# Output projection of eight token tiles moved among the attention's last exponentials, and one group's key loads moved behind a chain of divisors

**Trace summary.** The page is one execution under the profiler, slowest core; times in us unless marked ns, Lnnn a source line. Parts: engine busy times, 40 slices in busy tenths (PEclk is TensorE's granted clock), DMA queues, the critical chain, the costliest instruction groups (busy, mean ns, idle before and its releaser), DMA issues. The chain is left out here.

```text
span 905.2 us, 16683 instructions
## 1 busy us (share of the span) xinstructions
PE 830.5 (92%) x4934; PEld 449.4 (50%) x4935; DVE 645.3 (71%) x1472; ACT 468.8 (52%) x883; POOL 437.1 (48%) x720
## 2 busy tenths in 40 slices
PE   5978699999988999999999998989999989999993
PEld 3533133334533444444444432138644769888982
DVE  5587988898867888888788888437547336555648
ACT  2643154556654666666565666754313046555547
POOL 3422045603652433653435446531578848878820
PEclk9997698999998999999999999989999989999997
DMA  9654772210272121272211222325852235555566
GB/s 328 212 129 137 207 142 89 89 46 25 81 128 71 49 61 56 80 127 71 70 38 38 55 60 76 93 65 188 302 166 88 88 117 164 157 154 159 158 255 246
DMA packets 70182, 110.05 MB, mean 122 GB/s; under 512 B 16662, under 2 KB 49942, under 8 KB 69590
## 3 DMA queue, kind: packets, MB, share of 16 engines
q1 hardware_dynamic: 49430, 54.04, 22.9%
q0 software_dynamic: 16000, 45.70, 14.7%
q10 hardware_dynamic: 4672, 9.34, 3.4%
HBM read 62.53 MB, written 46.22 MB: 120 GB/s over the span
## 5 line engine op out<-in xcount | busy, mean ns | idle before, releaser
L1275 DVE TENSOR_REDUCE part_max<-ps_row 128x1 f32<-128x512 f32 (+3 forms) x560 | 353.6, 670 | 71.1 <-PE ps_row L1429 38.7
L1139 ACT ACTIVATE probs<-ps_st 128x1024 f32<-128x1024 f32 (+3 forms) x320 | 278.2, 896 | 204.6 <-PE ps_st L1408 188.2
L1333 PE MATMUL ps_o<-probs,v_all 128*17 128x512 f32 (+3 forms) x1280 | 150.4, 542 | 6.9 <-POOL probs L1009 5.6
L1429 PE MATMUL ps_row<-ks,qs 96*128 96x512 bf16 (+3 forms) x320 | 110.2, 379 | 13.7 <-DVE part_max L1275 9.3
L1429 PE MATMUL ps_row<-xt_ks,qs 96*128 96x512 bf16 (+3 forms) x320 | 104.5, 354 | 6.9 <-DVE part_max L1275 6.5
L1682 POOL DMA_INDIRECT yd<-moe_ys,moe_home x79 | 82.6, 1046 | 25.5 <-POOL moe_home L1676 13.4
L1408 PE MATMUL ps_st<-qs,ks 99*128 99x512 bf16 (+3 forms) x320 | 88.7, 360 | 2.9 <-DMA qs<-max_parts 2.7
L1408 PE MATMUL ps_st<-qs,xt_ks 99*128 99x512 bf16 (+3 forms) x320 | 85.7, 356 | 3.9 <-ACT probs L1139 2.8
L1702 PE MATMUL moe_ps_h<-moe_xs_t,moe_w_now 128*128 128x128 f32 x632 | 86.0, 280 | 1.3 <-ACT moe_xs_t L1607 0.8
L1702 PEld LDWEIGHTS moe_ps_h<-moe_xs_t,moe_w_now 128*128 128x128 f32 x632 | 78.4, 195 | 3.2 <-DVE moe_w_now L1569 2.0
L1429 PEld LDWEIGHTS ps_row<-ks,qs 96*128 96x128 bf16 x320 | 31.9, 100 | 95.6 <-DVE part_max L1275 52.8
(11 more groups left out here) (288 smaller groups left out, 1307.3 us busy)
## 6 DMA issues: line engine op xcount, KB each, us to landing
moe_xs<-xd SPq DMA_DIRECT2D x79, 129.0 KB
qk_parts<-probs SPq DMA_DIRECT2D x16, 384.0 KB, 4.2
qs<-qk_parts SPq DMA_DIRECT2D x96, 64.0 KB, 2.5
moe_xs<-xd POOLq DMA_DIRECT2D x47, 128.0 KB, 2.4
yd<-moe_ys POOLq DMA_DIRECT2D x47, 128.0 KB, 2.1
xd<-zeros POOLq DMA_DIRECT2D x2, 2048.0 KB, 15.5
moe_w<-in_w ACTq DMA_DIRECT2D x2, 2048.0 KB
w<-in_we SPq DMA_DIRECT2D x8, 512.0 KB
```

Source lines behind the costliest of these rows:

```text
L1139: act.activation(probs[:, at % NPB, :, off:CH], ps_st[at % 2][:, :, off:CH], ACT.Exp, scale=HD ** -0.5).then_inc(exp_done, 1)
L1275: dve.tensor_reduce(part_max[reduced % 2][:, h:h + k, i, j:j + 1], bank[:, 0:k * w].rearrange("p (h w) -> p h w", h=k), AX_X, ALU.max).the ...
L1333: mm = pe.matmul(ps_o[32 * q:32 * q + HD + 1, off:CH], m.v_all[:, k, g * HG + q, :], probs[:, (at + q // 2) % NPB, q % 2, off:CH], start=F ...
L1429: mm = pe.matmul(cols, qs[c][0:KROWS, h, i * P:(i + 1) * P], ks[g % 2][0:KROWS, h, j * CH:j * CH + w], start=True, stop=(j < c))
```

**Old kernel.**

| | us |
|---|---|
| median of 3 runs | 906.23 (905.91 to 911.66) |
| the profiled execution | 906.89, span 905.2 |
| PE busy | 830.5 (92%) |
| DVE busy | 645.3 (71%) |
| ACT busy | 468.8 (52%) |
| POOL busy | 437.1 (48%) |

**Task.**

```python
# layer 0, xn = layernorm(x)
scores = where(causal, q @ k.T / sqrt(16), min)       # 16 heads, 2048 x 2048
attn = softmax(scores) @ v
x = x + attn @ w_o.T + ffn0(xn)                       # ffn0: 16 experts, the best 2
# layer 1, xn = layernorm(x)
x = x + attn1(xn) + ffn1(xn)                          # ffn1: shared part, 16 experts, the best 4
```

**Modification.** Tiles 0 to 7 of the projection become units of the attention's plan, at exponentials 297 to 311; their moments are taken behind 306 and 313. The `share` units get positions of their own, so that the first two chunks of both halves come first. The second stage starts at tile 8: semaphores are set forward by what is already done, VectorE's order and TensorE's order are cut accordingly. The keys of the third group (g = 2) are loaded behind the `spread` of the second chunk (n = 1, which is k = 0, c = 1) instead of behind the turn of (1, 2).

```diff
-SHARES_FROM, SHARES_SPACE = 290, 2
+SHARES_AT = {0: 290, 4: 291, 1: 293, 5: 294, 2: 306, 3: 308, 6: 312}
+PROJECT_AT = (297, 299, 301, 303, 305, 307, 309, 311)
+MOMENTS_AT = (306, 313)
+BEFORE_LAST = len(PROJECT_AT)
...
-                due += [(max(at + later, SHARES_FROM + SHARES_SPACE * n) if name == "share" else at + later, name, n)
+                due += [(max(at + later, SHARES_AT[n]) if name == "share" else at + later, name, n)
...
+    due += [(at, "project", i) for i, at in enumerate(PROJECT_AT)] + [(at, "moments", c) for c, at in enumerate(MOMENTS_AT)]
...
+            def keys_of(g):
+
+                if g >= 2:
+                    sp.wait_ge(pv_done, last_pv(g - 2, C - 1))
+                load_keys(sp, m, g, slice(0, S), k_in[g % 2])
...
                     spread_divisors(sp, m, u[1])
+                    if SHARES[u[1]] == (0, 1):
+                        keys_of(2)
...
-                    if g + 1 < NG and c == (1 if g == 0 else 2):
-
-                        if g >= 1:
-                            sp.wait_ge(pv_done, last_pv(g - 1, C - 1))
-                        load_keys(sp, m, g + 1, slice(0, S), k_in[(g + 1) % 2])
+                    if (g, c) in ((0, 1), (2, 2)):
+
+                        keys_of(g + 1)
...
+                if u[0] == "moments":
+                    cs = slice(u[1] * TC, (u[1] + 1) * TC)
+                    dve.wait_ge(row_used, used(row_of["project", u[1] * TC + TC - 1]))
+                    for i in range(cs.start, cs.stop):
+                        step(dve.bn_stats(m.stat["bn"][:, i, :], m.x[:, i, :]))
+                    step.sync()
+                    for i in range(cs.start, cs.stop):
+                        step(dve.bn_aggr(m.stat["mv"][:, i, :], m.stat["bn"][:, i, :]))
+                    step.sync()
+                    step(dve.tensor_scalar(m.stat["var"][:, cs], m.stat["mv"][:, cs, 1], EPS, None, ALU.add))
+                    continue
...
+                if u[0] == "project":
+                    i = u[1]
+                    dve.wait_ge(summed, (i + 1) * TOP0)
+                    dve.tensor_tensor(m.x[:, i, :], bank[:, 0:D], m.x[:, i, :], ALU.add).then_inc(row_used, 1)
...
+                elif u[0] == "project":
+                    i = u[1]
+                    bank_free(n)
+                    pe.wait_ge(m.wo_in, 16 * KH)
+                    pe.wait_ge(m.shared, shares_upto(i // TC))
+                    for k in range(KH):
+                        mm = pe.matmul(bank[:, 0:D], m.o_t[:, 2 * k, i * P:(i + 1) * P], m.wo[k],
+                                       start=(k == 0), stop=(k == KH - 1))
...
-            for i in range(0, 5):
-                tile(i)
+            dve.sem_inc(added, BEFORE_LAST)
+            dve.sem_inc(bn_ready, BEFORE_LAST)
+            dve.sem_inc(mv_ready, BEFORE_LAST)
+            dve.sem_inc(std_wanted, BEFORE_LAST // TC)
             scales(0)
-            for i in range(5, 8):
-                tile(i)
-            invert_divisors(dve, m, last)
             tile(8)
             scales(1)
             tile(9)
+            tile(10)
+            invert_divisors(dve, m, last)
             best_of(0)
-            tile(10)
             share_heads(dve, m, last)
             slots_of(0)
...
-            pe.wait_ge(m.wo_in, 16 * KH)
-            project(range(0, 7))
+            project(range(8, 10))
             turn(range(0, 2))
-            project(range(7, 8))
+            project(range(10, 11))
             turn(range(2, 4))
-            project(range(8, 10))
             pe.wait_ge(w_in, 32)
             pe.wait_ge(ones_ready, 1)
+            add_gram(range(0, 2))
             score(range(0, 4))
-            project(range(10, 11))
-            add_gram(range(0, 2))
```

More of the change, by code:

```diff
@@ L705 @@
 SHARES = [(k, c) for k in range(2) for c in range(C)]
-NOT_ROWS = ("exp", "pv", "sum", "fetch", *(name for name, _ in SHARE_STEPS))
+NOT_ROWS = ("exp", "pv", "sum", "fetch", "moments", *(name for name, _ in SHARE_STEPS))
 def divisors_out(eng, m, g, c):
@@ L772, in stage_first @@
     turns = [u for u in plan if u[0] == "turn"]
-    row_of = {u[0:2]: n for n, u in enumerate(rows) if u[0] in "xhy"}
+    row_of = {u[0:2]: n for n, u in enumerate(rows) if u[0] in ("x", "h", "y", "project")}
     rank_at = rows.index(("rank",))
@@ L856, in masked_upto, with shares_upto @@
             return sum(u[3] >= TC * u[2] for u in exps[:at + 1])
+        def shares_upto(c):
+            order = [u[1] for u in plan if u[0] == "share"]
+            return 1 + max(order.index(SHARES.index((k, c))) for k in range(2))
         def used(n):
@@ L1258, in _ @@
                 bank = ps_row[n % NSM]
-                if u[0] == "x":
+                if u[0] == "project":
+                    i = u[1]
+                    dve.wait_ge(summed, (i + 1) * TOP0)
+                    dve.tensor_tensor(m.x[:, i, :], bank[:, 0:D], m.x[:, i, :], ALU.add).then_inc(row_used, 1)
+                elif u[0] == "x":
                     dve.tensor_copy(xs_t[:, u[1] % 2, :, :],
@@ L1921, in project @@
             def project(i):
-                dve.wait_ge(w_done, i + 1)
+                dve.wait_ge(w_done, i + 1 - BEFORE_LAST)
                 dve.tensor_tensor(m.x[:, i, :], ps_w[i % 2], m.x[:, i, :], ALU.add).then_inc(added, 1)
@@ L2125, in project @@
                     pe.wait_ge(m.shared, C + i // TC + 1)
-                    if i >= 2:
+                    if i >= BEFORE_LAST + 2:
                         pe.wait_ge(added, i - 1)
```

**Outcome.** New time over old: 1.0133, so slower.

The changed kernel is slower: its time is 1.0133 times that of the kernel before (95% interval 1.0091 to 1.0175), about 12 us more. Its runs took 918.78 and 918.96 us. Some other runs, of both kernels and of the four in the experiments, fell into a slower state of the chip and are left out of every ratio and median here. The profiled execution took 918.96 us, with a span of 917.2 us against 905.2.

What follows compares the result with a forecast made beforehand. The prediction took the attention around the change to be bound by TensorE, running its plan in order. Keys +8 and projections with second stage +3.5 on 906.2 gave 917.7, say 917 us; range 908 to 923.

Steps and rivals of the forecast that it cites:

- The old stall: Attention, third group: TensorE's 6.00 us wait with VectorE for the first gather behind key loads goes; -6, perhaps 1 more.
- The lateness: Third group's keys: issued behind the second chunk's spread, ending 306.99, but first read at 305.53; 1.5 us late.
- The size of the new stall: TensorE's first read of the third group's keys: loads need about 11 us, some 13 with landing; stall about 14.5.
- the keys' net: Third group's key loads in the attention: stall removed against stall added, together +8 us.
- The projections among the exponentials: Last exponentials: each of eight projections is 0.7 us too much, 5.8, less about 1; +4.5 us.
- the gap: Last exponentials: existing idle time that the projections would fill, taken as about 1 us.
- The second stage: Stage before the experts: removed TensorE work gives nothing, as experts wait for GpSimd's dispatch; only -1 us.
- the inversion of the last divisors: Second stage, in the dispatch's chain on VectorE: stands behind the second scales, comes only about 1 us sooner; -1.

**Why the prediction was right, and where its terms were off.**

The main cause, as forecast, is that the third group's keys come too late. The changed kernel issues the six key loads behind the spread of the second chunk's divisors, at 299.98 us, when TensorE is already standing at its first read of them; the last one lands at 302.3 + 12.3 = 314.6 us, and TensorE goes on at 314.70 after 15.96 us of idle time. With the keys' move alone, made to the kernel before, the time rose by a factor of 1.0092, with a stall of 16.42 us; with the same loads issued at 268.93 us instead, all else as in the changed kernel, there was no stall, and the factor fell from 1.0133 to 0.9955 (median 899.1 us, beside 904.75 for the kernel before).

Point by point:

- **The old stall.** The forecast was that 6.00 us of TensorE's waiting for VectorE, which waited for a gather queued behind the key loads, would go, and perhaps 1 more for the halved clock behind it. Right in its mechanism and somewhat small: the kernel with the key loads issued at 268.93 us, which has neither stall, takes 8.35 us less than the kernel before, counted from a store near 250 us that stands ahead of everything moved to the attention's last maxima. Behind the old stall TensorE was granted 0.50 of full speed from 274 to 279 us.
- **The lateness.** The forecast was that the loads stay behind the first read, since both follow the same plan, by 1.5 us. Right: the stall began at 314.70 - 15.96 = 298.74 us, and the loads went out at 299.98, 1.2 us later.
- **The size of the new stall.** The forecast was 14.5 us, with 13 for issue and landing of 1.5 MB. The stall was 15.96 us, with 14.6 from the first issue to the last landing. The forecast left out the clock behind it: TensorE, idle for 16 us, was granted 0.50 of full speed (1.2 GHz instead of 2.4) from 315 to 319 us. With that the stall costs 18.0 us, the difference between the changed kernel and the one without a stall over the same stretch. So the keys' net was 18.0 - 8.35 = +9.65 us where +8 was forecast.
- **The projections among the exponentials.** The forecast was 0.7 us for each of eight, 5.8, less about 1 for a gap that was there already; it wrote +4.5, though 5.8 - 1 is 4.8. The step was right (a pair of exponentials takes 2.81 us instead of 2.08), but the whole was mis-sized by half: the projections cost 2.3 to 2.4 us. Six profiles show it when they are compared at the same clock. In two of them, one without and one with the projections, TensorE's clock dips just ahead of the first projection's place. With the dip (0.72 and 0.74 of full speed over 6 us) the last exponentials took 44.64 us before the change and 46.93 with the projections moved alone; without it, 43.00 with the keys moved alone, and 45.33 to 45.44 in three kernels with the projections. The kernel before was profiled with the dip and the changed one without, so between these two only +0.8 is seen; the other 1.6 us are the dip. The failed term is the gap: in both kernels without the projections ScalarE stood idle once (2.40 us before 587.18 in the kernel before), TensorE waited 1.83 and 1.85 us behind it, and its clock then fell to 0.57 and 0.58 for 4 us, where all four with the projections had 1.00 and no such wait. By an estimate from these rows that is 1.8 + 0.3 (a second short wait) + 1.7 (4 us at 0.57) = 3.8 us which the projections filled, and not 1; 5.8 - 3.8 leaves 2.0. The times do not resolve so small a cost: the ratios 1.0133 for the whole change and 1.0092 for the keys alone have overlapping intervals.

```profile
588.25 0.60 PE L1408 MATMUL ps_st<-qs,xt_ks 99*128 99x512 bf16 x2 [1.83 <-ACT probs L1139]
589.17 0.60 PE L1408 MATMUL ps_st<-qs,xt_ks 99*128 99x512 bf16 x2 [0.31 <-ACT probs L1139]
```

- **The second stage.** The forecast was that the TensorE work taken out of it (eight times 0.86 us) would give nothing, since the experts wait for GpSimd's dispatch, and that the dispatch would end 1 us sooner. The first half is right, the second was wrong by 1.4 us: the stage took 0.4 us longer. (Two profiles with the old order have 126.78 and 124.98 us, three with the new one 126.59 to 127.41: on average a loss of about 1 us, and no gain.) The step that failed is that the inversion of the last divisors would come 1 us sooner. The change puts it behind the second tile group's scales and two tiles more, where it stood ahead of these scales before. The scales did come sooner (ScalarE's standard deviation for them 11.05 us after the attention's end instead of 13.74), but the inversion behind them did not (13.85 us instead of 13.61). In front of those scales TensorE waited 4.08 us for the first normalized tile and was granted 0.50 of full speed from 620 to 625 us, where the first transpositions are; in the kernel with the key loads at 268.93 us it was granted 0.77 there, and the inversion came after 13.11 us. The spread behind the inversion took longer as well (4.82 us for its eight issues instead of 3.57). With only that inversion moved ahead of the second scales, the experts' loads came 5.9 us sooner after the attention's end, and the ratio was 1.0063 instead of 1.0133 (the intervals overlap). TensorE, idle for 4.01 us before the experts in the changed kernel, followed with 1.43. That shows the dispatch's chain, and not TensorE, as what ended the stage.

The forecast of 917 us was close to the measured 918.9 partly by luck. Two terms were too small (the keys by 1.65 us, the second stage by 1.4) and one, the projections, too large (by 3.7 in this pair of profiles, 1.6 of it the dip), and 1.6 us of the difference between the two profiles lies ahead of everything that was moved. What the range rested on, the late keys, was right on its own.

The rows of TensorE's clock around the stall of the changed kernel and at the start of its second stage, from the view by stretches (the window, its length, the busy times, then PEclk, the granted clock, the DMA share and GB/s):

```profile
core 0: us, PE busy (x) PEld busy (x) DVE busy (x) ACT busy (x) POOL busy (x), PEclk, DMA share, GB/s
299.00:315.00 16.00, 0.30 (x4) 0.33 (x5) 0.26 (x2) 0.80 (x1) 1.42 (x4) 0.59 0.79 107
315.00:319.00 4.00, 4.00 (x23) 1.97 (x21) 1.81 (x3) 1.02 (x1) 0.94 (x2) 0.50 0.10 35
...
620.00:625.00 5.00, 4.09 (x14) 3.33 (x15) 0.52 (x3) 3.41 (x9) 0.00 (x0) 0.50 0.52 158
```

Not settled: why the spread's eight issues in the second stage took 4.82 us in the changed kernel (4.68 and 4.80 in two others with the same order) and 3.56 with the inversion earlier; and what makes the clock dip ahead of the first projection in two of six profiles.

**What to carry to other kernels.**

A large load has two deadlines: it must not stand in the queue ahead of a small transfer that an engine is about to wait for, and it must land before its own reader. Moving it past the first deadline is worth a stall (8.35 us here), moving it past the second costs a longer one (18.0 us); read both times from the trace, issue and first read, and put the load between them. When work is taken out of a stage, ask which chain ends the stage: eight projections less on TensorE gave nothing there, and one reciprocal of 0.3 us placed earlier in VectorE's order gave 5.9 us.

**What the hardware showed that was not expected.**

- A stall costs more than its length. Behind 15.96 us of idle time TensorE ran at 0.50 of its clock for about 4 us more, and the stall took 18.0 us in all from the kernel; the old one, 6.00 us idle and 0.50 for about 5 us, took 8.35.
- While the six loads of 256 KB ran and the engines of the core mostly waited, 299 to 315 us, 107 GB/s were moved in all, with a DMA share of 0.79. The longest landing was 12.3 us here and 12.1 us where TensorE ran on beside the same loads: in this pair of traces it made no difference to them whether the kernel stood or ran.
- A small transfer behind them waits for all of them: before, the gather of 16 KB was issued at 260.13 us, and VectorE could use it at 273.24, 0.2 us after the last load ahead of it had landed (128 KB of another weight, issued at 259.64, 13.4 us to landing). The Trainium skill, page "DMA: Bandwidth & Descriptors", section "Queues, rings and completion order", says that on each DMA engine descriptors are consumed in ring order; by that rule the gather has its turn behind the loads issued ahead of it, and the trace agrees with its 13.1 us. With no key load ahead of them, that weight's load landed after 2.2 us, and VectorE did not wait for the gather at all.
- A wait for a transfer can be listed as "issue" in the profile: the longest idle time of the changed kernel in the attention was.
